# A block's store asked for by ScalarE behind its own activations, with SP keeping the loads

**Trace summary.** The page is one execution under the profiler, slowest core; times in us unless marked ns, Lnnn a source line. Parts: engine busy times, 40 slices in busy tenths (PEclk is TensorE's granted clock), DMA queues, the critical chain, the costliest instruction groups (busy, mean ns, idle before and its releaser), DMA issues. The chain is left out here.

```text
span 2163.9 us, 31741 instructions
## 1 busy us (share of the span) xinstructions
PE 1882.9 (87%) x9262; PEld 1352.7 (63%) x9297; DVE 1765.0 (82%) x4900; ACT 1558.5 (72%) x3187; POOL 981.9 (45%) x1003
## 2 busy tenths in 40 slices
PE   1279999999969999999799999978888899998874
PEld 0168787778757888888578888844444444444443
DVE  7868898889868999999699999977777777777743
ACT  0045565556547999999689999958888888888874
POOL 0167777777734444444176666502222222222156
PEclk9989999999988999999899999989999999999998
DMA  1187888877865888888566666669999999999993
GB/s 33 48 322 271 283 280 279 289 276 272 287 230 196 273 271 264 267 272 268 191 218 233 230 228 233 208 229 415 416 413 418 417 408 416 407 403 402 411 336 117
DMA packets 213327, 618.42 MB, mean 286 GB/s; under 512 B 31652, under 2 KB 91413, under 8 KB 212772
## 3 DMA queue, kind: packets, MB, share of 16 engines
q1 hardware_dynamic: 166116, 490.78, 60.7%
q0 software_dynamic: 47040, 125.62, 17.5%
HBM read 335.59 MB, written 283.58 MB: 286 GB/s over the span
## 5 line engine op out<-in xcount | busy, mean ns | idle before, releaser
L462 POOL DMA_INDIRECT fresh<-agg_rows,gat_pos x392 | 398.7, 1017 | 389.2 <-issue 251.9
L713 PE MATMUL v_ps<-x_high,w_high 128*128 128x512 f32 x1176 | 483.6, 411 | 2.0 <-DVE x_low L1037 2.0
L1289 PE MATMUL sum_ps<-xb,ident 128*128 128x512 f32 (+1 forms) x784 | 409.9, 604 | 68.0 <-ACT xb L1386 40.4
L715 PE MATMUL v_ps<-x_high,w_low 128*128 128x512 f32 x1176 | 463.3, 394 | 0.0
L714 PE MATMUL v_ps<-x_low,w_high 128*128 128x512 f32 x1176 | 462.7, 393 | 0.0
L1049 DVE TENSOR_TENSOR_SCAN top<-mask,top,v_ps 128x512 f32<-128x512 bf16 x294 | 376.1, 1280 | 78.7 <-PE v_ps L715 69.0
L1386 ACT ACTIVATE xb<-sum_ps,shiftb,rstdb 128x256 f32<-128x256 f32 (+1 forms) x784 | 371.9, 569 | 60.1 <-DVE shiftb L1362 60.1
L1268 POOL DMA_INDIRECT out_dram<-slot,put_src x168 | 165.7, 986 | 540.9 <-ACT slot L1386 260.6
L1289 PEld LDWEIGHTS sum_ps<-xb,ident 128*128 128x128 f32 (+1 forms) x784 | 139.9, 190 | 222.1 <-issue 110.8
L1348 DVE BATCH_NORM_STATS2 bstatsb<-sum_ps 128x6 f32<-128x256 f32 (+1 forms) x784 | 272.2, 416 | 3.8 <-remote 2.6
L1037 DVE TENSOR_TENSOR x_low<-x_full,x_high 128x1024 fp32r<-128x1024 f32 x196 | 238.9, 1219 | 23.8 <-ACT x_high L554 20.4
(11 more groups left out here) (198 smaller groups left out, 2861.7 us busy)
## 6 DMA issues: line engine op xcount, KB each, us to landing
xb<-in_x_dram SPq DMA_DIRECT2D x130, 768.0 KB, 10.3
out_dram<-xb SPq DMA_DIRECT2D x130, 768.0 KB, 10.4
agg_cols<-agg SPq DMA_DIRECT2D x147, 512.0 KB, 3.6
agg_rows<-rows SPq DMA_DIRECT2D x98, 512.0 KB, 5.2
own<-agg_cols SPq DMA_DIRECT2D x98, 512.0 KB, 4.0
own_rows<-own SPq DMA_DIRECT2D x49, 512.0 KB, 6.7
own_f<-agg_cols SPq DMA_DIRECT2D x49, 512.0 KB, 10.0
slot<-own_rows SPq DMA_DIRECT2D x42, 512.0 KB, 10.6
```

The costliest lines, as they stand in the source:

```text
L462: nc.gpsimd.indirect_dma_start(to[:, g % FILLS, j, :], None, from_[:, :], bass.IndirectOffsetOnAxis(ap=places[:, t:t + 1], axis=0)).then_i ...
L713: nc.tensor.matmul(to[:, :], w_high[:, s, k, out_m], x_high[:, b, s, k, :], start=(start and k == 0), stop=False)
L715: ins = nc.tensor.matmul(to[:, :], w_low[:, s, k, out_m], x_high[:, b, s, k, :], start=False, stop=((one and s == 1 or not one and s == 0) ...
L1289: nc.tensor.matmul(to, ident[0:np_, 0:np_], xb[0:np_, n % NX, q:q + 2, :].rearrange("p r d -> p (r d)"), start=True, stop=False)
```

**Old kernel.**

| | before |
|---|---|
| time, median of 3 (range) | 2165.71 us (2164.63 to 2168.05) |
| profiled execution, its own time | 2165.64 us |
| its span | 2163.9 us |
| busy: TensorE / VectorE / ScalarE / GpSimd | 87% / 82% / 72% / 45% |
| mean granted TensorE clock | 0.971 |
| block stores `out_dram<-xb` | 130 of 768 KB, 10.4 us from issue to landing |

**Task.**

```python
for l in range(thetas.shape[0]):
    xi = x[src]
    xj = x[dst]
    e = jax.nn.relu((xj - xi) @ thetas[l].T + xi @ phis[l].T)
    agg = jax.ops.segment_max(e, src, num_segments=N)
    agg = jnp.where(agg < -1e+30, 0.0, agg)
    mu = agg.mean(axis=0)
    var = agg.var(axis=0)
    x = jax.nn.relu((agg - mu) * jax.lax.rsqrt(var + BN_EPS) * gammas[l] + betas[l])
return x
# around it, with the x of the input:
x = _layernorm(x + _L0_gnn_ref(x, src, dst, ...), axis=-1)
```

**Change tried.** ScalarE issues the store of block n directly after the six activations of that block, on its own DMA queue, once its last activation has counted up `y_b`. SP's sequence loses the store with its wait on `y_b`; its waits on landed stores, its loads and their order stay.

```diff
@@ sync
-                    def store(n):
-                        sp.wait_ge(y_b, PAIRS * (n + 1))
-                        sp.dma_start(block_of(out, out_blocks, n), buffer_of(n)).then_inc(out_done[n % NX], 16)
-
                     def credit(n):
@@
                     for n in range(last_block + 1):
-                        store(n)
                         if n >= 2:
                             credit(n - 2)
@@ scalar
+                    def store(n):
+                        act.wait_ge(y_b, PAIRS * (n + 1))
+                        act.dma_start(block_of(out, out_blocks, n), buffer_of(n)).then_inc(out_done[n % NX], 16)
+
@@
                     for n in range(last_block + 1):
                         of_block(n)
+                        store(n)
                         for g in groups_after[n]:
                             of_group(g)
                         activate_ahead(n)
```

**Outcome.** Run time went up by 2.4%.

The changed kernel takes 2217.07 us (median; 2216.53 to 2221.23) against 2166.69 us for the kernel before, four runs of each: the ratio is 1.0243, 95% interval [1.0231, 1.0255], some 50 us more. The forecast was 2176 us with an upper bound of 2198 us: the direction held, the size did not.

What follows compares the result with a forecast made beforehand. Full DMA engines, with ScalarE next, were taken to bound the closing stage; ScalarE's 4.51 + 0.38 = 4.89 us a block against 4.80, 0.09 us more over some 125 blocks, gives 11 us: 2176 us, between 2159 and 2198.

Steps and rivals of the forecast that it cites:

- the direction: Whole kernel: slower than before, given a chance of 0.58, against 0.22 for the same and 0.20 for faster.
- ScalarE stands close behind the DMA engines: Closing stage: DMA engines full at 406 to 411 GB/s, 4.80 us a block between stores, with ScalarE the next limit.
- ScalarE's own need: Closing stage: ScalarE alone needs about 4.51 us a block, against the stores' 4.80 us.
- the addition: ScalarE, each block: the store's issue of 0.34 us and the wait for its last activation add 0.38 us.
- the slack: ScalarE, 1560 to 2060 us: only waits for sdb (25.2 us) and own_f (4.8 us) are free, 0.29 us a block.
- the freed SP and the second queue: SP, freed of 227.3 and 137.7 us of waits, stops loads and stores delaying each other; given nothing against full DMA engines.
- a way to the fast side: SP's waits really delayed loads and two queues mix reads and writes better: 1% on 600 us, 2160 us; faster 0.20.

**Why the direction was right and the size wrong.**

**The cause.** The change makes ScalarE wait, after each block, until its own last activation has ended and counted up `y_b`, and only then issue the store. Nothing runs on ScalarE meanwhile, so the wait and the issue of 0.34 us are both exposed. ScalarE and VectorE wait for each other in a loop (variances, square root, shift, activations) that was already nearly the limit of the stage, and the loop passes the delay on to every block. Already before, the square root of a next block began 0.03 us after VectorE's variances in all 49 places where it followed a block between 1560 and 2060 us. With the kernel before left as it was, its stores on SP, and ScalarE merely given unused activations that hold back its next instruction by as much (0.41 us after the block's end, as with the store), the kernel took 2218.19 us, ratio 1.0242 [1.0221, 1.0262]; the change itself gave 2217.07 us, ratio 1.0243. The hold accounts for the whole loss.

**Right: ScalarE stands close behind the DMA engines, and an issue on it makes the stage slower.** The forecast put ScalarE's own need just below the step between stores. That step between stores went from 4.80 us to 5.21 us, and transfers disappeared from the chain of waits.

**Wrong: the addition, put at 0.38 us a block.** The forecast's sum was what the store adds to ScalarE, less what ScalarE has free. The addition was taken as the issue of 0.34 us and a little more, counted from the end of the last activation. But without the store ScalarE does not wait for that end: its next instruction began 0.13 us ahead of it where it waited for nobody, and 0.03 us ahead where it was the next block's square root. With the store it begins 0.41 to 0.42 us after it. So 0.55 us are added in 51 of the 96 blocks between 1560 and 2060 us and 0.45 us in 45, 0.50 us in the mean. The profile's record of an activation ends later than the engine is free for the next one; the Trainium skill, page "Perfetto Trace Analysis", section "DVE / Act Engine Instruction (TENSOR_ADD, Activation, etc)", puts the reported end at the acknowledged write, and the trace fits that, with the next instruction starting 0.13 us ahead of the reported end. The wait for the own activation alone, without any issue, moved the next instruction to 0.09 us after the end and cost a ratio of 1.0051 [1.0031, 1.0071], about 11 us.

**Wrong: the slack, put at 0.29 us a block.** This was the larger error, 0.21 us a block against 0.12 us. The sum took ScalarE's waits for `sdb` (the block's variances, from VectorE), 25.2 us in 30 waits, as most of the time in which an addition would vanish. They are no such time: 28 of them are the wait that follows every group, 0.88 to 0.89 us each, because VectorE begins the block's statistics behind the group's shift and then needs longer for six rows (2.08 us for the statistics, 0.51 and 0.17 us behind them) than ScalarE for the group's four (1.93 us). The group's work moves both together, and the wait stays however late ScalarE comes to the group: with the pause as long as the store's hold there were still 25 waits, 22.2 us. One such group in the kernel before, by ScalarE and by VectorE:

```profile
1812.60 0.58 ACT L1386 ACTIVATE xb<-sum_ps,shiftb,rstdb 128x256 f32<-128x256 f32 x1
1813.05 0.23 ACT L1383 ACTIVATE sdf<-sdf 128x4 f32<-128x4 f32 x1
1813.72 1.93 ACT L1386 ACTIVATE slot<-fin_ps,shiftf,rstdf 128x256 f32<-128x256 f32 x4 [0.44 <-DVE shiftf L1362]
1816.53 0.21 ACT L1383 ACTIVATE sdb<-sdb 128x6 f32<-128x6 f32 x1 [0.88 <-DVE sdb L1356]
```

```profile
1813.52 0.16 DVE L1362 SCALAR_TENSOR_TENSOR shiftf<-aggrf,rstdf 128x4 f32<-128x4 f32 x1
1813.60 2.08 DVE L1348 BATCH_NORM_STATS2 bstatsb<-sum_ps 128x6 f32<-128x256 f32 x6
...
1815.78 0.51 DVE L1353 BATCH_NORM_AGGREGATE aggrb<-bstatsb 128x2 f32<-128x6 f32 x6
1816.33 0.17 DVE L1356 TENSOR_SCALAR sdb<-aggrb 128x6 f32<-128x6 f32 x1
```

VectorE is busy from the shift at 1813.52 to 1816.50, and the square root follows at 1816.53. The first two lines show the overlap named above: the root begins at 1813.05, 0.13 us ahead of 1812.60 + 0.58. What could be absorbed is, by estimate, the scatter of the other places: in the kernel before, `own_f` after a block came in the mean 0.24 us later than at its earliest (27 places), and the square root of the next block 0.05 us later (49 places), together about 0.08 us for each of 104 blocks.

**The sum with the measured terms.** 0.50 - 0.08 = 0.42 us a block, times 131 stores is 55 us; the step grew by 0.41 us, and the interval of the ratio makes 50 to 55 us. The same accounting holds for the smaller holds. A pause that moved the next instruction by 0.20 or 0.10 us (0.15 in the mean) should cost (0.15 - 0.08) x 131 = 9 us, and cost a ratio of 1.0041, 9 us; the wait alone (0.22 or 0.12, mean 0.17) should cost 12 us, and cost 11; a pause of 0.10 us or nothing stays under the slack, and cost 1.0011 [0.9999, 1.0022], no clear difference. The forecast's own terms, 0.38 and 0.29, gave 0.09 us.

**Right to give the freed SP and the second queue nothing.** The forecast named a way to the fast side: loads no longer held up behind stores, and a better mix on two queues. With the store issued from ScalarE in its idle gap behind the next square root, both are there and the hold is not: 2169.23 us, ratio 1.0009 [0.9997, 1.0021]. No clear gain, and no clear loss either. The Trainium skill, page "DMA: Bandwidth & Descriptors", section "Issuing engines are not separate DMA queues", has transfers of all issuing engines end on the same 16 DMA engines, so that another issuer saves only sequencer time; this run agrees, with 408 GB/s between 1700 and 1850 us against 411 before.

**Not the cause: TensorE's clock.** With the change the granted clock of the stage fell from 1.00 to 0.93: most of the time at the level of 2.4 GHz, and some at 1.2 GHz. But with the unused activations and the stores on SP the clock was 0.99 to 1.00 and the time the same. Nor does the idle time tell the two apart: TensorE had waited 2.75 us ahead of the first pair of matmuls below, with the change, and 2.77 us ahead of the second, with the unused activations.

```profile
1811.31 1.68 PE L1284 MATMUL sum_ps<-xb,ident 128*128 128x512 f32 x2 [2.75 <-ACT xb L1381]
```

```profile
1808.96 1.10 PE L1290 MATMUL sum_ps<-xb,ident 128*128 128x512 f32 x2 [2.77 <-ACT xb L1387]
```

Why the two differ in clock at one rhythm was not tried.

**What to carry to other kernels.**

Measure an addition to an engine from where its next instruction would have begun, not from the end of the record before; a wait for the engine's own last result costs the overlap as well as what comes behind it. A recurring wait of one length may belong to the loop and be no slack, as the 0.88 us after every group here: look for who it waits for, and whether both sides move together. If an engine in the loop has to ask for a transfer of its own results, issue it one step later, behind an instruction that is already running, where no result is waited for.

**What the hardware showed that was not expected.**

- An issue of 0.34 us on ScalarE's queue costs next to nothing beside a running activation (0.46 us from one to the next with it, 0.45 us without; the whole kernel 2169.97 us, ratio 1.0019 [1.0007, 1.0032]) or in an idle gap (ratio 1.0009 [0.9997, 1.0021]), and nearly its full length behind a wait for the own result: the next instruction began 0.09 us after the block's end with the wait alone, and 0.41 to 0.42 us after it with wait and issue.
- The DMA engines' busy share is no measure of room: it read 1.02 at 411 GB/s in the kernel before, 0.99 at 379 GB/s with the change and 1.00 at 382 GB/s with the unused activations, while in the last two neither ScalarE nor TensorE waited for a transfer, and the stores landed in 7.9 us after the change instead of 10.4 us.
- Records of ScalarE overlap: an activation of 128x6 with a record of 0.23 us moved the next instruction by 0.10 us, one of 128x128 with 0.33 us by 0.20 us.
